# Dealing 58 searches over more steps, and moving the attention product within TensorE's step

### What does this kernel compute?

```python
# layer 1, over the edges
messages = concat(x[src], x[dst]) @ W_msg + b_msg
agg = segment_sum(messages, dst)
x = layernorm(x + concat(x, agg) @ W_upd + b_upd)
# layer 2, over the edges and one loop per row
h = (x @ W.T).reshape(n, 4, 32)
alpha = leaky_relu(sum(h * att_src)[src] + sum(h * att_dst)[dst], 0.2)
e = exp(alpha - segment_max(alpha, dst)[dst]); e = e / segment_sum(e, dst)[dst]
out = segment_sum(h[src] * (e + 1), dst)
x = layernorm(x + out)
```

### What was edited?

Three things are written differently. `searches(v)` deals the 58 searches of stage C as 2, 1, 1, 2, 1, 1, ... from step 0 on, so that steps 0 to 42 have some (step 42, the last, two). SP loads keys three steps ahead of that dealing: in its step v those of `searches(v + 3)`, which VectorE compares in its step v + 2. `C_MORE` puts the ten extra groups into steps 2, 7, 12, ... 47. In stage B, `e4` leaves the end of TensorE's step: step v does `transpose_x`, then `e4(v - 2)`, then `make_yz` and the rest. ScalarE's and VectorE's programs in stage B are as they were, and no instruction is added or removed on TensorE or VectorE.

```diff
-    C_MORE = range(30, NV, 2)
+    C_MORE = range(2, NV, 5)
...
+        def searches(v):
+            a, b = [min(A_NU + w + (w + 2) // 3, NU) for w in (v, v + 1)]
+            return range(a, b)
...
-            for u in range(A_NU, A_NU + 4):
-                load_src(u)
+            for v in range(3):
+                for u in searches(v):
+                    load_src(u)
             def step_c(v, i, s, gs, first):
-                for u in (A_NU + 2 * v + 2, A_NU + 2 * v + 3):
-                    if v > 0 and u < NU:
-                        load_src(u)
+                for u in searches(v + 3):
+                    load_src(u)
                 if v > 0 and v + 3 < NV:
                     load_ys(v + 3)
...
             def step_b(v, i, s, gs, first):
                 for g in gs:
                     transpose_x(g)
+                if v >= 2:
+                    e4(v - 2)
+                for g in gs:
                     make_yz(prior(g))
                 e2(v, s)
                 if not first:
                     e3(v - 1, (s + 1) % 2)
                 if not is_end(v):
                     e1(v + 1, i, s + 1)
-                if not first:
-                    e4(v - 1)
...
             over_b_steps(step_b)
+            e4(NV - 2)
             e3(NV - 1, (NV - 1) % 2)
             e4(NV - 1)
...
-                if A_NU + 2 * v < NU:
-                    look_up(A_NU + 2 * v)
+                for u in searches(v)[0:1]:
+                    look_up(u)
                 make_yz(prior(g))
-                if A_NU + 2 * v + 1 < NU:
-                    look_up(A_NU + 2 * v + 1)
+                for u in searches(v)[1:2]:
+                    look_up(u)
...
+            def end_of_four(u):
+                if u % 4 == 3 or u == NU - 1:
+                    name_rows(u // 4)
...
-                if u0 < NU:
-                    find(u0)
-                    if u0 + 2 < NU:
-                        reached(u0 + 2)
+                for u in now[0:1]:
+                    find(u)
+                    end_of_four(u)
+                for u in later[0:1]:
+                    reached(u)
...
-                if u0 < NU:
-                    find(u0 + 1)
-                    if u0 + 3 < NU:
-                        reached(u0 + 3)
-                    if v % 2 == 1 or u0 + 2 == NU:
-                        name_rows((u0 + 1) // 4)
+                for u in now[1:2]:
+                    find(u)
+                    end_of_four(u)
+                for u in later[1:2]:
+                    reached(u)
```

More of the change, by code:

```diff
@@ L1513, in alpha_max @@
                 v_.tensor_tensor(hE[:, :, now], hE[:, :, now], hD[:, :, now], ALU.max).then_inc(alpha_made, 1)
+            def end_of_four(u):
+                if u % 4 == 3 or u == NU - 1:
+                    name_rows(u // 4)
             def step_c(v, i, s, gs, first):
                 g = gs[0]
-                u0 = A_NU + 2 * v
+                now, later = searches(v), searches(v + 1)
                 if first:
-                    reached(u0)
-                    reached(u0 + 1)
+                    for u in now:
+                        reached(u)
                 if v >= 2:
```

### Where does the old version spend its time?

The page is one execution under the profiler, slowest core; times in us unless marked ns, Lnnn a source line. Parts: engine busy times, 40 slices in busy tenths (PEclk is TensorE's granted clock), DMA queues, the critical chain, the costliest instruction groups (busy, mean ns, idle before and its releaser), DMA issues.

```text
span 1326.3 us, 25677 instructions
## 1 busy us (share of the span) xinstructions
PE 1118.9 (84%) x6654; PEld 891.3 (67%) x6760; DVE 1020.1 (77%) x4022; ACT 841.2 (63%) x3439; POOL 819.4 (62%) x836
## 2 busy tenths in 40 slices
PE   2999999998999999998688778999549999999910
PEld 2888888887888888887566666777326555555500
DVE  5667777778888888887698889777788888888820
ACT  0665555566777777777467667888427777777720
POOL 5766666666555555550666656766006777677766
PEclk9999999999999999999799999999769999999965
DMA  3677677765666666665465556666418878888631
GB/s 84 181 218 214 211 213 212 217 207 190 223 225 224 223 224 224 223 223 207 140 182 177 182 168 182 189 193 190 143 32 266 267 265 264 269 265 264 205 113 41
DMA packets 161092, 263.16 MB, mean 198 GB/s; under 512 B 31293, under 2 KB 50155, under 8 KB 160947
## 3 DMA queue, kind: packets, MB, share of 16 engines
q1 hardware_dynamic: 131250, 222.47, 51.0%
q0 software_dynamic: 29696, 39.05, 11.9%
HBM read 143.79 MB, written 130.26 MB: 207 GB/s over the span
## 4 chain that ended last, share of the span: by engine, by line
PE 41%; POOL 18%; DVE 12%; issue 10%; ACT 9%; DMA 9%; SPq 1%; DVEq 0%; POOLq 0%; ACTq 0%
POOL out L659 16%; PE bank L730 13%; DMA heads_all<-src_cols 4%; DMA y_e<-src_cols 4%; PE bank L757 3%; PE bank L756 3%; PE bank L838 3%; ACT squares L958 3%; ACT squares_e L958 3%; PE bank L736 3%; PE bank L715 3%; PE bank L727 3%; PE bank L821 3%; PE bank L822 2%; DVE out_st L1263 2%
## 5 line engine op out<-in xcount | busy, mean ns | idle before, releaser
L730 PE MATMUL bank<-w_yz,x_t 128*128 128x256 f32 x1568 | 404.6, 381 | 8.8 <-DVE out_st L1263 5.2
L958 ACT ACTIVATE squares<-bank 128x256 bf16<-128x256 f32 (+1 forms) x784 | 291.7, 379 | 121.3 <-PE bank L730 121.2
L730 PEld LDWEIGHTS bank<-w_yz,x_t 128*128 128x128 f32 x1568 | 298.7, 191 | 55.5 <-issue 0.6
L659 POOL DMA_INDIRECT out<-rows,dst_inner x196 | 217.5, 1109 | 110.6 <-issue 66.3
L629 POOL DMA_INDIRECT ring<-y_rows,q_i x196 | 196.2, 1001 | 135.9 <-DMA ring<-src_rows 82.9
L588 POOL DMA_INDIRECT ring<-in_x,heads_all x196 | 185.9, 949 | 129.5 <-PE bank L736 84.4
L588 POOL DMA_INDIRECT ring<-in_x,src_i x196 | 185.3, 945 | 90.8 <-issue 52.5
L1263 DVE TENSOR_TENSOR out_st<-bank,s_z 128x256 f32<-128x256 f32 x392 | 166.2, 424 | 13.4
L958 ACT ACTIVATION_READ_ACCUMULATOR squares<-bank 128x1 f32 (+1 forms) x784 | 157.9, 201 | 0.0
L1258 DVE RECIPROCAL s_z<-root_z 128x2 f32<-128x2 f32 x392 | 63.3, 161 | 95.4 <-ACT root_z L973 91.4
L1242 DVE COPY x_t<-bank 128x512 f32<-128x512 f32 x148 | 101.4, 685 | 36.9 <-PE bank L715 36.9
(11 more groups left out here) (285 smaller groups left out, 2282.4 us busy)
## 6 DMA issues: line engine op xcount, KB each, us to landing
x_in<-in_x SPq DMA_DIRECT2D x195, 256.0 KB
out<-out_st SPq DMA_DIRECT2D x195, 256.0 KB, 2.1
src_rows<-delta SPq DMA_DIRECT2D x49, 256.0 KB
y_rows<-y_e SPq DMA_DIRECT2D x49, 256.0 KB, 2.6
node_rows<-node SPq DMA_DIRECT2D x49, 256.0 KB
h_rows<-delta SPq DMA_DIRECT2D x49, 256.0 KB, 2.4
ring<-src_rows SPq DMA_DIRECT2D x49, 256.0 KB, 4.1
ring<-node_rows SPq DMA_DIRECT2D x49, 256.0 KB, 4.1
```

Source lines behind the costliest of these rows:

```text
L659: pool.indirect_dma_start(out[:, :], bass.IndirectOffsetOnAxis(ap=dst_inner[0:EARLY, t:t + 1], axis=0), rows[0:EARLY, t, :], None, bounds_ ...
L730: mm = pe.matmul(bank[0:parts, b, j * 256:j * 256 + 256], x_t[:, k % 2, r:r + parts], w_yz[:, :], start=False, stop=True, skip_group_check ...
L958: return nc.scalar.activation(squares_to, in_, ACT.Square, scale=float(D) ** -0.5, accum_out=out1)
```

### How long did it take before?

| | us |
|---|---|
| median of 3 runs (1329.49 to 1331.12) | 1330.23 |
| the profiled execution | 1328.07 |
| its span, first to last instruction | 1326.3 |
| TensorE busy | 1118.9 |
| VectorE busy | 1020.1 |
| ScalarE busy | 841.2 |
| GpSimd busy | 819.4 |

### What did the forecast say?

TensorE seemed to bound stage B; in stage C, VectorE and GpSimd's gathers lay close, with search work unevenly spread. Savings of 11 us (stage B) and 21 us (stage C) made 32, so a median of 1298 us, range 1284 to 1317.

### Faster or slower?

Change in run time: -2.6%.

The changed kernel takes 1295.24 us (median of 4 runs, 1294.92 to 1296.51), the kernel before 1329.86 in the same comparison: a ratio of 0.9737, 95% interval 0.9725 to 0.9749. The forecast was 1298 in a range of 1284 to 1317, so the time is 2.8 us under it and inside. The profiled execution took 1294.92 us, its span is 1293.2.

A forecast was written before the change was run, and what follows sets the result against it.

The forecast's parts named there:

- The step that carries it: Stage B: the next group's 0.44 us of transposes fill TensorE's 0.39 us gap, ending its wait for ScalarE's copy.
- The round of VectorE and ScalarE: Stage B: this second loop needs 6.74 us, so 0.16 saved in each of 31 group steps, 5.0 us.
- The term of 9 x 0.70: Stage B: nine steps behind a step without a group fall from 7.44 to 6.74 us, 6.3 us saved.
- the bound of 20 us: Stage B: most that could be saved, with TensorE's own 6.51 us in every group step.
- The first term: Stage C: earlier key loads remove all 18.4 us of VectorE's waits for them.
- First group's roots: Stage C, later steps: searches ahead of finish_dense cover these waits; of 12.7 us only 3.8 stays.
- Second group's roots: Stage C, ten two-group steps: waits for these roots grow from 15 to 19 us, 1.9 a step.
- Near ties of one-search steps: Stage C: VectorE's 4.4 us nearly ties with the other engines; 26 steps x 0.1 cost 2.6 us.
- The first and third: Rivals: stage B gains nothing (1309 us, chance 0.09); stage B turns slower, its dense product delayed (1341 us, chance 0.05).
- The second: Rival: GpSimd's gathers become stage C's bound, perhaps held back by a busier VectorE; 1314 us, chance 0.12.
- The fourth rival: Both stages gain more, stage B 17 us and stage C 27; 1286 us, chance 0.10.
- The fifth: Rival: loads still land late in SP's longer queue and stage B gains nothing; 1329 us, chance 0.04.

The follow-up runs named there:

- e4: Not a run: a TensorE product of stage B, which the change moves from the end of TensorE's step to behind transpose_x.
- seventh run: Changed kernel with stage B's keep_a reading first, keep_h behind the roots waiting for keep_a, and a TensorE product waiting for keep_h: 1296.87 us.
- third run: Kernel before with only the key loads one step sooner, old dealing and extra groups kept: 1306.96 us, ratio 0.9842.
- run 25: Not a label: the words "in the third run 25 waits went" mean 25 waits that went in the third run.
- first run: Kernel before with the moved product of stage B alone: 1319.38 us, ratio 0.9922.
- fifth run: Changed kernel with the ten extra groups back in steps 30, 32, ... 48, searches still dealt 2, 1, 1: 1302.27 us.
- ninth run: Changed kernel, two-group steps of stage C: TensorE's c4 ahead of the second group's product, VectorE's keep_h2 ahead of its scaling: 1288.38 us, ratio 0.9706.

### Why was the prediction right, point by point?

**Stage B: 11 us forecast, 10.0 measured in the profile and 10 by the run alone.** The step that carries it held: 0.44 us of transposes fill the hole of 0.39, and the nine rows in which `e4` still waits for ScalarE's copy belong to steps without a group. The sizes of the steps were off both ways, and that their sum came out within some 1 us is partly luck.
- The round of VectorE and ScalarE was taken as 6.74, the wait of 0.16 subtracted from 6.90. It is 6.65, 0.25 shorter. From `y_e` to the start of the last root the two kernels take the same 4.63 us (545.58 to 550.21, 555.88 to 560.51); from there to `delta` it is 1.11 before (to 551.32) and 0.86 after (to 561.37). VectorE's last scaling, before, then changed, starts 0.53 and 0.52 behind the root:

```profile
550.74 0.42 DVE L1263 TENSOR_TENSOR out_st<-bank,s_z 128x256 f32<-128x256 f32 x1
```

```profile
561.03 0.42 DVE L1270 TENSOR_TENSOR out_st<-bank,s_z 128x256 f32<-128x256 f32 x1
```

  Before, `delta` starts 0.16 behind the end of that row, which is the bracket; after, it starts 0.08 ahead of the end, as VectorE's rows do where no wait lies between them. A wait that goes gives its bracket and this overlap.
- Behind a step without a group 6.74 was taken; it is 7.01, and the 0.24 for TensorE stayed. The term of 9 x 0.70 was 9 x 0.43.
- By kind of step, over all 49 `y_e`: the steps that follow a step with a group (30 in the stretch, where the forecast counted 31) gave 5.7 us for 5.0, the nine behind a step without a group 3.9 for 6.3, and the nine without 0.4 for nothing. Thirty times 0.25 would have been 7.5, but five of these steps were shorter than 6.90 before already, and seven take 6.67 to 7.09 after. In the longest, `y_e` at 530.52 to `y_e` at 537.61, `keep_h` waits 0.33 for the store of `h` out of its one buffer; what lengthens the others was not settled.
- TensorE's own step, the bound of 20 us, was put at 6.51 and is 6.47 to 6.48 (seventh run). The bound was real, but it took an edit on the other two engines to come near it.

**Stage C: 21 us forecast, 21.7 measured.** The first term, 18.4 us of waits for loads, is right and is shown by both ends: the lead alone brings it, and the dealing without it turns slower. The rest of the sum came out right with wrong terms, by luck.
- *First group's roots* were taken as 12.7 us, all that VectorE's idle time leaves when the second groups' 15 are taken off, and 3.8 was to stay. The waits for roots before are 21.8 us in 39 rows, of which 20 in the ten steps with two groups make the 15; the 19 others, of about 0.36, are 6.8. The other 5.9 us were no wait for roots at all, and the change hardly reached them: 7.0 us of the changed kernel's 30.8 idle are no wait for roots or keys, against 8.5 before. In the changed kernel five waits for first groups' roots are left, 1.7 us. The term is 5.1, not 8.9.
- *Second group's roots* were to grow by 4 us, to 19; they took some 22. Seven pairs of waits stand at about 1.96 a step, as forecast, and the last at 1.5, but two are 3.6, one of them this:

```profile
821.46 0.17 DVE L1265 RECIPROCAL s_z<-root_z 128x2 f32<-128x2 f32 x1 [2.47 <-ACT root_z L980]
...
823.25 0.17 DVE L1265 RECIPROCAL s_z<-root_z 128x2 f32<-128x2 f32 x1 [1.17 <-ACT root_z L980]
```

- *Near ties of one-search steps*, 2.6 us, did not come as waits for roots: outside the ten steps with two groups the only ones are the five of the search-free steps at the end.
- So the dealing took 5 us at the first groups and gave 7 back at the second. The forecast had it at a gain of 8.9 - 4 - 2.6 = 2.3 us; by the third run it is nothing.
- *VectorE's busy time* was held at 238.4, and is 234.4 (235.7 with the lead alone). No instruction got shorter: the 192 copies of `keep_h2` take 53.6 us and the 58 of `keep_xt` 39.5 in both. VectorE's rows overlap by some 0.08 us where one follows another without a wait (644.44 with 0.34 us, the next at 644.70), and the busy time counts that once. A wait that goes takes such a piece with it: in the third run 25 waits went, and 2.6 us of busy time. So the stretch is 265.2 us with 30.8 of them idle, where 266.4 with 28 idle was the sum: two errors of 3 and 4 us that cancel by luck.

**The rivals.** The first and third (no gain, or a loss, in stage B) fell with the first run. The second, gathers as the bound, did not come in the changed kernel, where no engine waits for a gather. Its place is real: in the fifth run such waits appear when the long steps are not spread, and cost 6.6 us, not 16. Its reason, that a busier VectorE holds GpSimd back, is not borne out. The gathers of steps 1 to 48, changed kernel and ninth run:

```profile
L634 POOL DMA_INDIRECT ring<-y_rows,q_i x182 | 181.8, 999 | 76.1 <-issue 52.1 <-DMA ring<-src_rows 23.7 <-DVE q_i L1334 0.3
```

```profile
L634 POOL DMA_INDIRECT ring<-y_rows,q_i x182 | 181.9, 1000 | 68.9 <-issue 51.6 <-DMA ring<-src_rows 16.6 <-DVE q_i L1335 0.6
```

999 ns at VectorE busy 88%, 1000 ns at 92%, against 997 and 996. The Trainium skill, "SBUF — State Buffer", section "Who interferes with whom", states the lock that the forecast cites for VectorE's two-port modes. No run here shows whether any of VectorE's instructions was in such a mode, so the equal times do not test the page; the forecast took it that gathers should lengthen with VectorE's share, whatever its instructions are.

The fourth rival (both further, 1286: 17 us in stage B, 27 in stage C) did not come by this change, but two more edits, `keep_h` out of the round and the second group covered, took the kernel to 1282.8, with 16.0 us less in stage B and 29.8 less in stage C than before. The fifth (nothing to see) fell with the result: no load from `src_cols` is waited for.

### What carries over to other kernels?

When a load waits behind a queue, move it earlier before anything is dealt anew: one line gave the third stage what three edits were made for, and the dealing without it made that stage 39 us longer. When a hole of one engine is closed, read the next round instruction by instruction, from a row to the same row of the next step; a bracket shows one wait of it, and the round's length is known when its own rows are followed from start to start. When a copy is moved out of such a round, look at who must not overwrite what it reads, and in which kind of step: the move of `keep_h` gave nothing in two forms, and 7 us once it was made in steps with a group alone.

### What had not been expected

A lower busy time does not mean less work: VectorE's busy time in stage C fell by 3.9 us with the same instructions of the same durations, only because they stood closer. Idle time worked out as length less busy time then understates what a removed wait gives.
